# Identity and causal part made on GpSimd, and the causal part of three score units written before the first input

**Profiler page.** The page is one execution under the profiler, slowest core; times in us unless marked ns, Lnnn a source line. Parts: engine busy times, 40 slices in busy tenths (PEclk is TensorE's granted clock), DMA queues, the critical chain, the costliest instruction groups (busy, mean ns, idle before and its releaser), DMA issues.

```text
span 66.4 us, 1348 instructions; the slowest of 8 cores (65.2 to 66.4 us)
## 1 busy us (share of the span) xinstructions
PE 53.8 (81%) x542; PEld 41.7 (63%) x542; DVE 32.5 (49%) x72; ACT 20.6 (31%) x50; POOL 16.2 (24%) x37
## 2 busy tenths in 40 slices
PE   5999999999996999987966759999779999990000
PEld 5979779997554988654544534554268999980000
DVE  0000904789833645599876970331067046138720
ACT  5201242978632000000245665647201242200000
POOL 6880068040692187100000000000006500002130
PEclk9999999999999999999999999999999999999995
DMA  0798999999820000000000000000000000000002
GB/s 0 201 233 162 307 263 178 298 302 352 309 104 0 0 0 10 0 0 0 0 0 0 0 0 5 10 0 0 0 0 10 0 0 0 0 0 0 0 0 79
DMA packets 1589, 4.68 MB, mean 71 GB/s; under 512 B 176, under 2 KB 560, under 8 KB 1328
## 3 DMA queue, kind: packets, MB, share of 16 engines
q1 hardware_dynamic: 1584, 4.61, 24.9%
HBM read 4.48 MB, written 0.13 MB: 69 GB/s over the span
## 4 chain that ended last, share of the span: by engine, by line
PE 68%; DVE 12%; ACT 5%; DMA 5%; issue 4%; POOL 2%; POOLq 0%; DVEq 0%
PE D L415 7%; PE V L478 6%; PE T L610 6%; DMA front_sb<-in_front 5%; PE T L344 4%; DVE nmax L751 4%; ACT p L650 4%; PE T L415 3%; PE V L624 3%; PE D L624 3%; PE T L359 3%; PE D L359 3%; PE T L368 3%; PE T L424 2%; PE T L405 2%
## 5 line engine op out<-in xcount | busy, mean ns | idle before, releaser
L274 POOL TENSOR_TENSOR rstd<-var_eps,neg_half 128x1 f32<-128x1 f32 x4 | 2.3, 579 | 36.5 <-DVE var_eps L715 27.9
L344 PE MATMUL T<-const-bfloat16-1.0 128*128 128x128 bf16 x114 | 9.7, 248 | 0.8 <-PEq L902 0.8
L344 PEld LDWEIGHTS T<-const-bfloat16-1.0 128*128 128x128 bf16 x114 | 8.7, 114 | 1.8 <-issue 1.5
L650 ACT ACTIVATE p<-T 128x512 f32<-128x512 f32 x7 | 4.0, 596 | 13.2 <-PE T L424 12.3
L424 PE MATMUL T<-q_row,k_row 32*128 32x256 f32 x36 | 6.8, 400 | 0.0
L751 DVE TENSOR_REDUCE nmax<-D 128x4 f32<-128x1024 f32 x4 | 4.9, 1226 | 2.2 <-PE T L415 1.1
L415 PE MATMUL D<-k_row,q 32*128 32x256 f32 x32 | 4.5, 398 | 1.6 <-ACT p L650 0.8
L751 DVE TENSOR_REDUCE nmax<-T 128x4 f32<-128x1024 f32 x4 | 4.9, 1223 | 0.8 <-PE T L415 0.8
L415 PE MATMUL T<-k_row,q 32*128 32x256 f32 x32 | 4.5, 398 | 0.9 <-ACT p L650 0.9
L415 PEld LDWEIGHTS D<-k_row,q 32*128 32x128 f32 x32 | 2.9, 184 | 2.7 <-DVE nmax L751 1.4
L424 PEld LDWEIGHTS T<-q_row,k_row 32*128 32x128 f32 x36 | 4.0, 184 | 0.4 <-DVE q_row L757 0.4
(11 more groups left out here) (137 smaller groups left out, 105.7 us busy)
## 6 DMA issues: line engine op xcount, KB each, us to landing
up_sb<-in_up SPq DMA_DIRECT2D x1, 1024.0 KB, 12.5
down_sb<-in_down SPq DMA_DIRECT2D x1, 1024.0 KB, 14.2
row_sb<-in_row SPq DMA_DIRECT2D x1, 576.0 KB, 9.7
op_sb<-in_out_proj SPq DMA_DIRECT2D x1, 384.0 KB, 7.3
cross_sb<-in_cross SPq DMA_DIRECT2D x1, 323.0 KB, 6.1
expert_sb<-in_expert SPq DMA_DIRECT2D x1, 264.0 KB, 13.1
wq_sb<-in_wq SPq DMA_DIRECT2D x1, 261.0 KB, 3.5
front_sb<-in_front SPq DMA_DIRECT2D x1, 256.0 KB, 3.2
```

The costliest lines, as they stand in the source:

```text
L274: nc.gpsimd.tensor_tensor(rstd[:, k:k + 1], var_eps[:, k:k + 1], neg_half[:, :], ALU.pow).then_inc(rstd_ready, 1)
L344: nc.tensor.matmul(to[:, 0:P], ones_b, ones_b, start=True, stop=True)
L650: nc.scalar.activation(p2[:, n, :, :].rearrange("p c t -> p (c t)"), T2_HOME[n], ACT.Exp).then_inc(p2_ready, 1)
```

**Old kernel.**

| what | value |
| --- | --- |
| time, median of 3 runs | 68.55 us |
| the profiled execution: its own time | 68.51 us |
| the profiled execution: span of its slowest core (core 2) | 66.4 us |
| spans of the eight cores | 65.2 to 66.4 us |
| mean granted TensorE clock, die 0 and die 1 | 0.982 and 0.978 |
| TensorE busy | 53.8 us, 81% of the span |
| VectorE, ScalarE, GpSimd busy | 32.5, 20.6, 16.2 us |
| chain of waits: share of TensorE, VectorE, ScalarE, GpSimd | 68%, 12%, 5%, 2% |
| load of the constants | 131 KB, 4.5 us from issue to landing |

**Task.**

```python
K_latent, V_latent = X @ WKc_w.T, X @ WVc_w.T
K, V = K_latent @ WKu_w.T, V_latent @ WVu_w.T
Q = X @ WQ_w.T + WQ_b
scores = einsum('bhqd,bhkd->bhqk', Q_h, K_h) / sqrt(dh)
causal = tril(ones((Tx, Tx), dtype=bool))
scores = where(causal, scores, -1e9)
attn = softmax(scores, axis=-1)          # times V, then WO, then
x = layernorm(x + attention)             # cross-attention and the feed-forward follow
```

**Patch.** The load of the constants goes. Its six small mask columns move to the end of the load of the cross-attention's weights, so the two mask operations of VectorE now wait for that load. GpSimd makes the float and bf16 identity and the bf16 causal part at its start, ahead of its other fills, and signals `causal_ready` and `ident_ready`. TensorE runs 14 warm-up matmuls in place of 28, waits for `causal_ready`, writes the causal part of units 0, 1 and 3, and then waits for the first input. Unit 2 keeps its causal matmul where it was. VectorE's two casts go.

```diff
-        c_sb = sb("c_sb", [P, C_ALL])
-        ident_f = c_sb[:, C_IDENT:C_IDENT + P]
+        ident_f = sb("ident_f", [P, P])
+        ones_f = sb("ones_f", [P, P])
+        zeros_f = sb("zeros_f", [P, P])
...
             sp.dma_start(kv_sb[:, :], kv_up).then_inc(kv_in, 16)
-            sp.dma_start(c_sb[:, :], consts).then_inc(const_in, 16)
             sp.dma_start(cross_sb[:, :], cross).then_inc(cross_in, 16)
...
+            link(nc.gpsimd.memset(zeros_f[:, :], 0.0))
+            link(nc.gpsimd.memset(ones_f[:, :], 1.0))
+            link(nc.gpsimd.affine_select(ident_b[:, :], ones_f[:, :], [[-1, P]], ALU.is_equal, 0.0, base=0, channel_multiplier=1))
+            nc.gpsimd.affine_select(causal_b[:, :], zeros_f[:, :], [[-1, P]], ALU.is_ge, CAUSAL, base=0, channel_multiplier=1).then_inc(causal_ready, 1)
+            pool.wait_ge(causal_ready, 1)
+            nc.gpsimd.affine_select(ident_f[:, :], ones_f[:, :], [[-1, P]], ALU.is_equal, 0.0, base=0, channel_multiplier=1).then_inc(ident_ready, 1)
+            pool.wait_ge(ident_ready, 1)
             link(nc.gpsimd.memset(neg_half[:, :], -0.5))
...
+            def causal1(u):
+                nc.tensor.matmul(S1[u], ident_b[:, :], causal_b[:, :].unsqueeze(1).broadcast_to([P, UNIT, P]),
+                                 start=True, stop=False, skip_group_check=True)
+
             def scores1(u):
                 if u == 2:
                     pe.wait_ge(k1_ready, 1)
-                nc.tensor.matmul(S1[u], ident_b[:, :], causal_b[:, :].unsqueeze(1).broadcast_to([P, UNIT, P]),
-                                 start=True, stop=False, skip_group_check=True)
+                if u == 2:
+                    causal1(u)
...
             def turn1(u):
                 pe.wait_ge(e1_ready, u + 1)
+                if u == 0:
+                    pe.wait_ge(ident_ready, 1)
...
-            warm(28)
+            warm(14)
+            pe.wait_ge(causal_ready, 1)
+            for u in (0, 1, 3):
+                causal1(u)
             pe.wait_ge(front_in, 16)
...
-            pe.wait_ge(consts_ready, 1)
             scores1(0)
...
-            dve.wait_ge(const_in, 16)
-            nc.vector.tensor_copy(ident_b[:, :], ident_f)
-            nc.vector.tensor_copy(causal_b[:, :], c_sb[:, C_CAUSAL:C_CAUSAL + P]).then_inc(consts_ready, 1)
             dve.wait_ge(wq_in, 16)
...
+            dve.wait_ge(cross_in, 16)
             dve.wait_ge(row_in, 16)
-            nc.vector.tensor_scalar(mask_q[:, :], mask_t, c_sb[:, C_ROWS:C_ROWS + 1], c_sb[:, C_ROWS + 1:C_ROWS + 2], ALU.mult, ALU.add).then_inc(masks_ready, 1)
+            nc.vector.tensor_scalar(mask_q[:, :], mask_t, cross_sb[:, X_ROWS:X_ROWS + 1], cross_sb[:, X_ROWS + 1:X_ROWS + 2], ALU.mult, ALU.add).then_inc(masks_ready, 1)
```

More of the change, by code:

```diff
@@ L59 @@
 FFN_PIECES = 4
-C_IDENT, C_CAUSAL, C_ROWS = 0, P, 2 * P
-C_ALL = C_ROWS + 2 + 2 * 2
 Q_BIAS, Q_HEAD1 = KC * DIM, KC * DIM + KC
@@ L71, with mask_columns @@
 X_BQ, X_BK, X_MASK = DIM + 3 * SEQ, DIM + 3 * SEQ + 2, DIM + 3 * SEQ + 4
-X_ALL = X_MASK + KC
+X_ROWS = X_MASK + KC
+X_ALL = X_ROWS + 2 + 2 * 2
 R_MASK, R_BO, R_BV, R_GAMMA, R_BETA = 0, DIM, 2 * DIM, 2 * DIM + SEQ, 3 * DIM + SEQ
 R_ALL = 4 * DIM + SEQ
[L79 to L85, removed]
+def mask_columns():
+    c = np.zeros((P, 2 + 2 * 2), np.float32)
+    row = np.arange(P) % STRIP
     for half in range(2):
         of_head = row // HEAD2 == half
[L88 to L94, removed]
+        c[of_head, 2 + 2 * half] = 1.0
+        c[row == MAX_AT + half, 3 + 2 * half] = 1.0
+        c[row == PEN_1, 3 + 2 * half] = 1.0
+        c[row == PEN_2, 2 + 2 * half:4 + 2 * half] = (-1.0, 1.0)
+    c[row < BASE, 0] = HEAD2 ** -0.5
+    c[row == PEN_1, 0:2] = (NEG, -NEG)
+    c[row == PEN_2, 0:2] = (-NEG, 0.0)
     return c
@@ L100, in head_columns, with build @@
     return (np.arange(P)[:, None] // HEAD1 == np.arange(TILE1)[None, :]).astype(np.float32)
-def build(nc, consts, front, wq, kv_up, row, cross, out_proj, expert, up, down, out):
+def build(nc, front, wq, kv_up, row, cross, out_proj, expert, up, down, out):
     es = ExitStack()
@@ L210, in build @@
         UP = [T[0][:, 0:DIM], T[0][:, BANK:BANK + DIM], T[1][:, 0:DIM], T[1][:, BANK:BANK + DIM]]
-        const_in, front_in, wq_in, kv_in = sem("const_in"), sem("front_in"), sem("wq_in"), sem("kv_in")
+        front_in, wq_in, kv_in = sem("front_in"), sem("wq_in"), sem("kv_in")
         row_in, cross_in, op_in = sem("row_in"), sem("cross_in"), sem("op_in")
         expert_in, up_in, down_in = sem("expert_in"), sem("up_in"), sem("down_in")
-        consts_ready = sem("consts_ready")
+        causal_ready, ident_ready = sem("causal_ready"), sem("ident_ready")
         v1_ones = sem("v1_ones")
@@ L367, in turn1 @@
                 for j in range(UNIT):
-                    mm = nc.tensor.transpose(T[0][:, (u % 2) * BANK + j * P:(u % 2) * BANK + (j + 1) * P], e1[:, u, j, :], ident_f)
+                    mm = nc.tensor.transpose(T[0][:, (u % 2) * BANK + j * P:(u % 2) * BANK + (j + 1) * P], e1[:, u, j, :], ident_f[:, :])
                 mm.then_inc(e1_t_mm, 1)
@@ L393, in turn_sums1 @@
                     pe.wait_ge(v2_raw_ready, 1)
-                nc.tensor.transpose(S[u // 2][:, u % 2 * P:(u % 2 + 1) * P], raw1[:, u, :], ident_f).then_inc(raw1_t_mm, 1)
+                nc.tensor.transpose(S[u // 2][:, u % 2 * P:(u % 2 + 1) * P], raw1[:, u, :], ident_f[:, :]).then_inc(raw1_t_mm, 1)
             def turn_att1(c):
@@ L399, in turn_att1 @@
                     pe.wait_ge(att1_t_ready, c)
-                nc.tensor.transpose(ATT1_T[c], att1[:, c * P:(c + 1) * P], ident_f).then_inc(att1_t_mm, 1)
+                nc.tensor.transpose(ATT1_T[c], att1[:, c * P:(c + 1) * P], ident_f[:, :]).then_inc(att1_t_mm, 1)
             def project1(c):
@@ L460, in turn_max @@
                 for c in range(KC):
-                    mm = nc.tensor.transpose(NMAX_T[g][:, c * P:(c + 1) * P], nmax2[:, g, c, :], ident_f)
+                    mm = nc.tensor.transpose(NMAX_T[g][:, c * P:(c + 1) * P], nmax2[:, g, c, :], ident_f[:, :])
                 mm.then_inc(nmax2_mm, 1)
@@ L487, in turn_sums2 @@
                 for c in range(KC):
-                    mm = nc.tensor.transpose(SUMS2_T[r][:, c * P:(c + 1) * P], raw2[:, r, c * P:(c + 1) * P], ident_f)
+                    mm = nc.tensor.transpose(SUMS2_T[r][:, c * P:(c + 1) * P], raw2[:, r, c * P:(c + 1) * P], ident_f[:, :])
                 mm.then_inc(raw2_t_mm, 1)
-            warm(28)
+            warm(14)
+            pe.wait_ge(causal_ready, 1)
+            for u in (0, 1, 3):
+                causal1(u)
             pe.wait_ge(front_in, 16)
@@ L544, in _ @@
             pe.wait_ge(xo_ready, 1)
-            nc.tensor.matmul(Y1, ident_f, xo[:, :], start=True, stop=False, skip_group_check=True)
+            nc.tensor.matmul(Y1, ident_f[:, :], xo[:, :], start=True, stop=False, skip_group_check=True)
             turn_sums1(2)
@@ L579, in _ @@
             pe.wait_ge(x1_ready, 1)
-            nc.tensor.matmul(M[:, 0:DIM], ident_f, x1[:, :], start=True, stop=False, skip_group_check=True)
+            nc.tensor.matmul(M[:, 0:DIM], ident_f[:, :], x1[:, :], start=True, stop=False, skip_group_check=True)
             pe.wait_ge(p2_ready, HEADS - 2)
@@ L595, in _ @@
                 pe.wait_ge(att2_ready, KC + c + 1)
-                mm = nc.tensor.matmul(M[:, c * P:(c + 1) * P], att2[:, c, :], ident_f, start=False, stop=True, skip_group_check=True)
+                mm = nc.tensor.matmul(M[:, c * P:(c + 1) * P], att2[:, c, :], ident_f[:, :], start=False, stop=True, skip_group_check=True)
             mm.then_inc(y2_mm, 1)
@@ L601, in _ @@
             for c in range(KC):
-                nc.tensor.transpose(X2_T[c], x2_mid[:, c * P:(c + 1) * P], ident_f).then_inc(x2_t_mm, 1)
+                nc.tensor.transpose(X2_T[c], x2_mid[:, c * P:(c + 1) * P], ident_f[:, :]).then_inc(x2_t_mm, 1)
             warm(6)
@@ L786, in _ @@
             turned1(1)
+            dve.wait_ge(cross_in, 16)
             dve.wait_ge(row_in, 16)
-            nc.vector.tensor_scalar(mask_q[:, :], mask_t, c_sb[:, C_ROWS:C_ROWS + 1], c_sb[:, C_ROWS + 1:C_ROWS + 2], ALU.mult, ALU.add).then_inc(masks_ready, 1)
+            nc.vector.tensor_scalar(mask_q[:, :], mask_t, cross_sb[:, X_ROWS:X_ROWS + 1], cross_sb[:, X_ROWS + 1:X_ROWS + 2], ALU.mult, ALU.add).then_inc(masks_ready, 1)
             for half in range(2):
-                at = C_ROWS + 2 + 2 * half
-                nc.vector.tensor_scalar(mask_k[:, half, :], mask_t, c_sb[:, at:at + 1], c_sb[:, at + 1:at + 2], ALU.mult, ALU.add).then_inc(masks_ready, 1)
+                at = X_ROWS + 2 + 2 * half
+                nc.vector.tensor_scalar(mask_k[:, half, :], mask_t, cross_sb[:, at:at + 1], cross_sb[:, at + 1:at + 2], ALU.mult, ALU.add).then_inc(masks_ready, 1)
             turned1(2)
@@ L877, in laid_out @@
     shared = dict(
-        consts=constants(),
```

(2 more changed lines are left out.)

**Effect.** The kernel now needs 4.8% more time.

The change makes the kernel slower: 72.22 us (median of 4 executions, 71.92 to 74.31) against 68.69 us, a ratio of 1.0485 with a 95% interval of 1.0415 to 1.0554. Later executions of the change gave 73.15 us (median of 6) and once 67.85 us: which cores are late changes from one execution to the next, in that single one none was, and the slowest of the eight counts. The profiled execution took 74.31 us; the ratio leaves it out, as one of its cores also had its clock drop in mid-kernel.

What follows compares the result with a forecast made beforehand. The prediction took TensorE to set the pace around the change: 3 x 0.22 = 0.66 us leaves its path, VectorE gives back about 0.1 us, so 68.55 - 0.6 = 67.9 us, range 67.2 to 69.3.

Steps and rivals of the forecast that it cites:

- ahead of the load there is room: TensorE before the first load: 14 warm-ups end at 2.35 us, three causal matmuls at 3.65 us, load lands near 4.0 us.
- a broken warm-up: TensorE's start: a select of 1 us or more delays load's matmuls 0.5 us; 70.0 us; slower by over 2% 0.10.
- The gain: Causal matmuls before the scores: three of four leave the path, 3 x 0.22 = 0.66 us, likeliest 0.6 us net.
- a VectorE that is almost full: VectorE between 12.7 and 18 us: almost full, so it should give back about 0.1 us of the gain.
- GpSimd's part: GpSimd's start: two fills and three selects add 1.6 us, swallowed by 3.83 us idle; causal part ready near 2.0 us.
- the dropped load: Constants' load, landed at 6.58 us before scores near 9.2 us: gates nothing, so removing it is worth about nothing.

**Why the prediction was wrong.**

The prediction was 67.9 us, 67.2 to 69.3, with 0.10 for slower by over 2%. The kernel took 72.2 us.

**The main cause.** With 14 warm-up matmuls and three causal ones, TensorE's work ahead of the first input now ends at about 3.56 us. On many cores the input lands later, and TensorE stands still for up to 1 us. A core that idles there can miss the rise of its matmul pace that otherwise comes by 4 to 6.5 us; it stays at the low pace until 13 us as a rule, in single traces until 8 or 15 us (4 matmuls that take 0.71 us at the fast pace take 1.22 us), and by the first maxima of the scores or soon after it is 1.8 to 4.7 us behind. Over 11 executions of the change, 13 of 88 cores were late (spans of 68.0 to 70.5 us, where a typical core has 65.4 us) and 4 more, which also had their clock drop in mid-kernel, took 72.5 to 72.7 us (two of them were traced, and both had started late). In the kernel before 3 of 232 were late. The slowest of eight cores is the time, so 10 of 11 executions lost. Eight warm-up matmuls added behind the causal ones took the kernel to 68.33 us with 0 of 32 cores late; two more causal matmuls in the same place to 67.93 us with 0 of 72. Taking two warm-up matmuls out of the otherwise untouched kernel before gave 71.51 us and 4 of 32 late cores, taking eight out 72.83 us (the mid-kernel drop has a part in this one) and 19 of 40.

**Which cores are late** follows the length of the idle stretch. In the three traces of the change, the five cores that started late had idled 0.48, 0.51, 0.57, 0.69 and 0.95 us before the input; the other 19 had idled 0.48 us or less.

**The step that failed** is "ahead of the load there is room". The three causal matmuls were put to end at 3.65 us and the load to land near 4.0 us, and the rest was counted as slack that costs nothing. The end was right to 0.1 us (3.56 us). The landing was read off one core; over the cores of the traces it lies between about 3.3 and 4.7 us. And the slack was what the kernel before had filled: its 28 warm-up matmuls leave at most 0.31 us idle on any core of its trace. The stretch was priced as time, where its worth was the pace of the 9 us behind it.

**The way to a slower kernel that the prediction did name** was a broken warm-up: the pace rises late if a select on GpSimd (the instruction that makes the causal part) takes 1 us or more, so that TensorE waits for the causal part. That is the right mechanism with the wrong trigger and size. A select took 0.29 us and TensorE did not wait for it. Idle time came anyway, behind the causal matmuls. The price was also low: 70.0 us was forecast, for two to three more microseconds at the low pace, and it stays for up to 9 more; the start alone cost one core 3.8 us. The trace of the kernel before could have warned. At about 4 us the same group is at the fast pace on core 4 and at the low pace on core 2:

```profile
4.09 0.71 PE L495 MATMUL M<-front_sb 128*128 128x128 f32 x4 [0.22 <-DMA front_sb<-in_front]
...
4.02 1.22 PE L495 MATMUL M<-front_sb 128*128 128x128 f32 x4
```

So the rise already differed from core to core, and the slowest of eight counts.

**What held.** The gain: the typical core (median of the spans below 67 us) went from 65.9 to 65.4 us, 0.5 us against the 0.6 us forecast. Its parts are less even than forecast. Three units were to give 0.22 us each, less about 0.1 us for a VectorE that is almost full; on core 2 the first unit starts 0.22 us sooner, the gap between units 0 and 1 is gone, and from the first maxima to the first mask VectorE needs 4.72 us in place of 4.96 us. That is 0.46 us, so about 0.2 us went where 0.1 us was forecast. With the idle stretch filled by two causal matmuls the gain shows in the time, ratio 0.9908 (0.9876 to 0.9939). GpSimd's part and the dropped load are worth nothing by themselves: with 28 warm-up matmuls and the causal ones back in their places the ratio was 0.9979 (0.9915 to 1.0044); only the mid-kernel drop, in 8 of its 88 cores, lifted its plain median to 71.34 us.

**The two paces in the traces.** The causal matmuls ahead of the input follow each other by (3.13 - 2.28)/2 = 0.43 us, which is 512 columns at 1.2 GHz; the one left in the scores' stage takes about 0.22 us, which is near 2.4 GHz. The Trainium skill, in TensorE: Matmul & The Clock Gate, section "What's actually happening", says that "the default state is throttled, and activity releases the throttle". The traces agree: every core starts at the low pace, and some whose activity broke off before the input kept it until 8 to 15 us. The granted clock of core 6 is recorded as 1.00 from 0 to 32 us, while its groups of 4 float matmuls up to that at 8.36 us take 1.17 to 1.22 us where 0.71 us is the fast pace. The same page of the Trainium skill, in "Seeing it yourself", warns that the recorded events of the gate are not to be trusted alone, and that holds here.

**What stays open.** Why one core with a given idle stretch rises in time and another does not: with 20 warm-up matmuls two cores idled 0.84 and 0.86 us and rose before 8 us, and one with 26 idled 0.41 us and rose at nearly 13 us. The late cores of the change mostly reach 69 to 70.5 us and those of the kernel before with fewer warm-ups mostly 69 us; in the traces three of the former rise at 13 to 13.5 us and one at 15 us, the latter at 12 to 13 us, and why is not known. The drop of the clock in mid-kernel was not studied. It may not be independent of the start: 7 of 88 cores of the change and 7 of 40 with 20 warm-up matmuls had it, against 7 of 232 in the kernel before and 2 of 104 with the stretch filled, but 8 of 88 had it too where 28 warm-up matmuls were kept and only GpSimd's making was new. It adds to the time of the change and is no part of the cause named above. One of the first four executions of the kernel before took 73.02 us; its core spans are not on record and it is in none of the counts.

**What to carry to other kernels.**

Warm-up work ahead of the first input should reach the latest landing of that input on any core, not its usual one. Here work until about 4.4 us was enough, with landings up to about 4.5 us in the traces of the two kernels that had it. Useful work may replace warm-up matmuls, but for at least the same time, and what is short is to be filled up. Before cutting it, look at the same early group on all cores; if its duration differs from core to core, the pace is a draw there, and with eight cores the worst draw is the time. A gain of 0.5 us on every core is worth nothing if it makes one core in five late by 2 to 5 us.

**What the runs showed of the hardware.**

- The low pace can last 9 to 11 us into a stretch that TensorE fills almost wholly: after 0.48 us of idle time core 6 worked from 4.25 us on (busy 6.75 of the 7 us to 11 us), and its pace rose only at about 13 us; another core's, after 0.57 us of idle time, rose at about 15 us.
- The recorded granted clock does not show it: the late cores with 20 and 26 warm-up matmuls have mean clocks of 0.984 to 0.990, as high as those of cores in time (but for three cores at 71.2 to 71.3 us with 0.963 and 0.964). Only the durations tell.
- Content mattered little: ahead of the input, matmuls of 512 columns with one weight load each kept cores from being late as well as matmuls of 128 columns did (0 of 72 and 0 of 32 late cores).
- A select over 128 x 128 elements took 0.29 us on GpSimd, for bf16 and float output alike.
